# A fused attention and expert layer: x1 put into the first result memory, dense jobs beside the index steps, another order of the last sums

### What does this kernel compute?

```python
x  = layernorm(x + attention(x))              # 8 x 512 tokens of 128, 16 heads of 8, causal, rotary: this is x1
logits = x1 @ gate_weight.T                   # 4096 tokens, 8 experts
scores = softmax(logits, -1).T                # (8, 4096)
vals, idx = top_k(scores.reshape(-1), 8192)   # the 8192 best (expert, token) pairs of all
gate = zeros((8, 4096)).at[idx // 4096, idx % 4096].add(vals)
h  = gelu(einsum('sd,edf->esf', x1, W1) + b1)     # F = 512
y  = einsum('esf,efd->esd', h, W2) + b2
out = einsum('es,esd->sd', gate, y) + gelu(x1 @ Ws1 + bs1) @ Ws2 + bs2
x  = layernorm(x1 + out)
```

### Which lines change?

`accd` begins with x1 (written from `xn` by each batch's DMA) where it began with zeros, so `base_rows` only transposes the shared result; it now stands in the loop of the shared expert, two batches behind. The up products of the first two dense jobs are issued between the first four index steps, and later index steps come two jobs later. Selection and counts are merged into fewer VectorE operations, with bf16 operands for the products over ties. The final accumulating DMAs go by `SUM_ORDER`, batch 7 first; the last dense job, (1, 7), then adds onto `ysh` after both DMAs of its batch. There are six gather buffers, eight before.

```diff
-ROWS_AHEAD = 8
+ROWS_AHEAD = 6
...
                 sp.dma_start(rows[:, :, 0:D], xn[:]).then_inc(xd_out, 16)
+                sp.dma_start(by_row(accd)[:, bass.ds(n * NC, NC), :], xn[:]).then_inc(xd_out, 16)
...
+    SUM_ORDER = (LAST,) + tuple(range(LAST))
...
-            sp.dma_start(xd[TOK:ROWS, :].rearrange("(c p) d -> p c d", p=P), zeros[:, 0:KC, :]).then_inc(pad_out, 16)
+            sp.dma_start(xd[TOK:ROWS, :].rearrange("(c p) d -> p c d", p=P), zeros).then_inc(pad_out, 16)
+            for c in range(0, NCH, KC):
+                sp.dma_start(by_row(acce)[:, c:c + KC, :], zeros[:, :, 0:D]).then_inc(pad_out, 16)
             for sums in (accd, acce):
-                for b in range(NB):
-                    sp.dma_start(by_row(sums)[:, NC * b:NC * (b + 1), :], zeros[:, :, 0:D]).then_inc(pad_out, 16)
-                sp.dma_start(sums[TOK:ROWS, :].rearrange("(c p) d -> p c d", p=P), zeros[:, 0:KC, 0:D]).then_inc(pad_out, 16)
+                sp.dma_start(sums[TOK:ROWS, :].rearrange("(c p) d -> p c d", p=P), zeros[:, :, 0:D]).then_inc(pad_out, 16)
...
-                pool.wait_ge(out_done, ORDER.index((ND - 1, b)) + 1)
+                pool.wait_ge(out_done, ORDER.index((ND - 1 - (b == LAST), b)) + 1)
...
-            early = [b for d, b in ORDER[:-2] if d == ND - 1]
-            last = [b for _, b in ORDER[-2:]]
             pool.wait_ge(added[1], 16 * KC * (NQ // 2))
-            for b in early:
+            for b in SUM_ORDER:
                 sum_odd(b)
             pool.wait_ge(added[0], 16 * KC * (NQ - NQ // 2))
-            for b in early:
-                sum_even(b)
-            for b in last:
-                sum_odd(b)
-            for b in last:
+            for b in SUM_ORDER:
                 sum_even(b)
...
+            def base_copy(t):
+                act.wait_ge(base_tr, t + 1)
+                nc.scalar.activation(ysh[:, t * S:(t + 1) * S], pe_ps[:, 5, :], ACT.Copy).then_inc(base_out, 1)
...
+                if t > 1:
+                    base_copy(t - 2)
...
-                    if tile_at(i) is not None or f % 2 == 0:
+                    if tile_at(i) is not None or f % 2 == 0 or i < 2:
...
-                nc.tensor.matmul(pe_ps[:, 6, NS:2 * NS], before[:], equal[:].rearrange("p e c -> p (e c)"),
-                                 start=True, stop=True, skip_group_check=True).then_inc(eq_sums, 1)
+                ties_in, above_in = (x[:].rearrange("p e c -> p (e c)") for x in (equal, above))
+                nc.tensor.matmul(pe_ps[:, 6, 0:NS], ones_b[:], ties_in, start=True, stop=True)
+                nc.tensor.matmul(pe_ps[:, 6, NS:2 * NS], before_b[:], ties_in, start=True, stop=False, skip_group_check=True)
+                nc.tensor.matmul(pe_ps[:, 6, NS:2 * NS], minus_b[:], above_in, start=False, stop=True,
+                                 skip_group_check=True).then_inc(eq_sums, 1)
 
...
+            def base_rows(t):
+
+                pe.wait_ge(y_shared, t + 1)
+                if t > 0:
+                    pe.wait_ge(base_out, t)
+                for c in range(NC):
+                    at = slice(t * S + P * c, t * S + P * (c + 1))
+                    last = nc.tensor.transpose(pe_ps[:, 5, P * c:P * (c + 1)], ysh[:, at], id_sb)
+                last.then_inc(base_tr, 1)
...
+                if t > 1:
+                    base_rows(t - 2)
...
-
-            def base_rows(t):
-
-                if t == 0:
-                    pe.wait_ge(y_shared, NT)
-                if t > 1:
-                    pe.wait_ge(base_out, t - 1)
-                for c in range(NC):
-                    at = slice(t * S + P * c, t * S + P * (c + 1))
-                    to = pe_ps[:, 5 - t % 2, P * c:P * (c + 1)]
-                    nc.tensor.matmul(to, ysh[:, at], id_sb, start=True, stop=False)
-                    nc.tensor.matmul(to, x1h[:, at], idr[:], start=False, stop=False)
-                    last = nc.tensor.matmul(to, x1l[:, at], idr[:], start=False, stop=True)
-                last.then_inc(base_tr, 1)
+            base_rows(NT - 2)
+            base_rows(NT - 1)
 
...
-                    pe.wait_ge(base_out, NT)
+                    pe.wait_ge(y_shared, NT)
...
+                else:
+                    pe.wait_ge(base_out, NT)
...
-            for q in range(AHEAD):
-                base_rows(2 * q)
-                base_rows(2 * q + 1)
-                ranks(q)
-            for i in range(JOBS + 2):
+            ranks(0)
+            for f in range(NF):
+                up(0, f)
+            ranks(1)
+            for f in range(NF):
+                up(1, f)
+                if f % 2 == 1:
+                    ranks(2 + f // 2)
+            down(0)
+            rows_in(0)
+            for i in range(2, JOBS + 2):
                 if i < JOBS:
                     up(i, 0)
                     up(i, 1)
-                if i > 1:
-                    rows_out(i - 2)
+                rows_out(i - 2)
                 if i < JOBS:
                     up(i, 2)
                     up(i, 3)
-                if AHEAD + i < NQ:
-                    ranks(AHEAD + i)
+                if AHEAD + i - 2 < NQ:
+                    ranks(AHEAD + i - 2)
                 if (q := tile_at(i + 1)) is not None:
                     rows_in(q)
-                if 0 < i <= JOBS:
+                if i <= JOBS:
                     down(i - 1)
...
-                nc.vector.tensor_scalar(hit[:, 0, :], flat, thr[:, 0:1], 0.0, ALU.is_gt, ALU.add, accum_out=count[:, 1:2])\
-                  .then_inc(counted, 1)
+                nc.vector.tensor_scalar(above[:].rearrange("p e c -> p c e"), score[:], thr[:, 0:1], 0.0, ALU.is_gt, ALU.add,
+                                        accum_out=count[:, 1:2]).then_inc(counted, 1)
                 nc.vector.tensor_scalar(equal[:].rearrange("p e c -> p c e"), score[:], thr[:, 0:1], None, ALU.is_equal)\
                   .then_inc(eq_done, 1)
+                nc.vector.tensor_scalar(least[:].rearrange("p e c -> p c e"), score[:], thr[:, 0:1], None, ALU.is_ge)
+                nc.vector.memset(upto[:, 0:1], 0.0)
 
             def select():
 
                 dve.wait_ge(totalled, ROUNDS + 1)
                 nc.vector.tensor_scalar(need[:], pe_ps[:, 7, 1:2], -1.0, float(TOPK), ALU.mult, ALU.add)
                 dve.wait_ge(eq_sums, 1)
-                nc.vector.tensor_tensor_scan(upto[:], ones_row[:], pe_ps[:, 6, 0:NS], 0.0, ALU.mult, ALU.add)
-                dve.drain()
-                nc.vector.tensor_tensor(upto[:], upto[:], pe_ps[:, 6, 0:NS], ALU.subtract)
+                nc.vector.tensor_tensor_scan(upto[:, 1:NS], ones_row[:, 1:NS], pe_ps[:, 6, 0:NS - 1], 0.0, ALU.mult, ALU.add)
                 dve.drain()
                 nc.vector.tensor_tensor(rank[:], upto[:], pe_ps[:, 6, NS:2 * NS], ALU.add)
                 dve.drain()
-                nc.vector.scalar_tensor_tensor(upto[:], rank[:], need[:, 0:1], equal[:].rearrange("p e c -> p (e c)"),
-                                               ALU.is_lt, ALU.mult)
-                dve.drain()
-                nc.vector.tensor_tensor(sel[:, 1:1 + NS].rearrange("p (e c) -> p e c", e=NE),
-                                        hit[:, 0, :].rearrange("p (c e) -> p e c", e=NE),
-                                        upto[:].rearrange("p (e c) -> p e c", e=NE), ALU.add).then_inc(sel_done, 1)
+                nc.vector.scalar_tensor_tensor(sel[:, 1:1 + NS], rank[:], need[:, 0:1], least[:].rearrange("p e c -> p (e c)"),
+                                               ALU.is_lt, ALU.mult).then_inc(sel_done, 1)
...
-            nc.vector.tensor_copy(ncol[:, 0:NS], pe_ps[:, 6, 0:NS])
-            dve.drain()
-            nc.vector.tensor_reduce(nexp[:], ncol[:, 0:NS].rearrange("p (e c) -> p e c", e=NE), AX.X, ALU.add)
+            nc.vector.tensor_reduce(nexp[:], pe_ps[:, 6, 0:NS].rearrange("p (e c) -> p e c", e=NE), AX.X, ALU.add)
...
+                if i == JOBS - 1:
+                    dve.wait_ge(fin_in[LAST], 32)
...
                 steps_of(q)
+                hidden_low((q - 1) // 2, 2 * (q - 1) % NF)
+                hidden_low((q - 1) // 2, 2 * (q - 1) % NF + 1)
                 indices(q)
...
+            for f in (2, 3):
+                hidden_low(1, f)
+            rows_low(0)
+            for i in range(2, JOBS + 2):
+                further = AHEAD + i - 2 < NQ
                 if further:
-                    steps_of(AHEAD + i)
+                    steps_of(AHEAD + i - 2)
                 if i < JOBS:
                     hidden_low(i, 0)
-                if i > 1:
-                    gated(i - 2)
+                gated(i - 2)
                 if i < JOBS:
                     hidden_low(i, 1)
                 if further:
-                    indices(AHEAD + i)
+                    indices(AHEAD + i - 2)
                 if (after_q := tile_at(i + 1)) is not None:
                     rows_low(after_q)
```

More of the change, by code:

```diff
@@ L100 @@
 ROUNDS = 15
+BEYOND = 2.0 * TOK * NE
 TRIES = 4
@@ L357, in dve_norm @@
```

(61 more changed lines are left out.)

### Where does the old version spend its time?

One profiled execution on the slowest core, in us unless ns is written; L12 is line 12 of the kernel. 1 busy time (PEld: TensorE's weight loads), 2 busy tenths in 40 slices (PEclk: granted clock), 3 DMA queues, 4 the chain that ended last, 5 costly groups with the idle time before them and its releaser, 6 DMA issues. The chain is left out here.

```text
span 799.7 us, 15699 instructions
## 1 busy us (share of the span) xinstructions
PE 699.4 (87%) x4617; PEld 496.5 (62%) x4617; DVE 563.8 (71%) x1597; ACT 524.4 (66%) x1078; POOL 461.6 (58%) x662
## 2 busy tenths in 40 slices
PE   4799999999999999999997797898989999999910
PEld 1455665555655556566564675687878888888800
DVE  2777778777787787777773556749887887767635
ACT  1277757667677667676776677426777778888704
POOL 5265646655656456564544756333677776886650
PEclk8799999999999999999998889989999999999965
DMA  3513214225242051321501920171666766777295
GB/s 97 112 34 80 51 38 132 62 50 130 52 125 66 20 158 35 104 72 46 143 5 59 287 98 0 44 295 29 179 171 179 196 148 189 222 181 179 27 183 133
DMA packets 58548, 88.16 MB, mean 110 GB/s; under 512 B 10832, under 2 KB 39632, under 8 KB 53488
## 3 DMA queue, kind: packets, MB, share of 16 engines
q1 hardware_dynamic: 45968, 75.30, 32.5%
q0 software_dynamic: 12512, 12.04, 9.6%
HBM read 53.61 MB, written 21.13 MB: 93 GB/s over the span
## 5 line engine op out<-in xcount | busy, mean ns | idle before, releaser
L628 ACT ACTIVATE pexp<-ps 128x512 f32<-128x512 f32 (+1 forms) x384 | 192.1, 527 | 110.1 <-PE ps L735 108.6
L853 DVE TENSOR_REDUCE rmax<-ps 128x2 f32<-128x256 f32 (+3 forms) x256 | 206.7, 820 | 67.3 <-PE ps L715 49.4
L605 POOL TENSOR_SCALAR_AFFINE_SELECT pexp<-pexp 128x256 f32<-128x256 f32 x256 | 98.6, 409 | 154.4 <-ACT pexp L628 148.3
L735 PE MATMUL ps<-qk,km 128*128 128x512 f32 (+3 forms) x512 | 165.1, 367 | 2.1 <-ACT pexp L628 2.1
L735 PEld LDWEIGHTS ps<-qk,km 128*128 128x128 f32 x512 | 90.1, 189 | 80.5 <-ACT pexp L628 59.6
L1618 DVE TENSOR_TENSOR hl<-h,hh 128x256 fp32r<-128x256 f32 (+1 forms) x180 | 90.1, 516 | 39.1 <-ACT hh L1244 36.5
L749 PE MATMUL ps<-pexp,vaug 128*32 128x512 f32 (+3 forms) x1024 | 97.0, 454 | 3.1 <-POOL pexp L605 3.0
L1130 POOL DMA_INDIRECT xg<-xd,idx x58 | 62.1, 1070 | 48.3 <-DVE idx L1593 33.0
L722 PE MATMUL ps<-km,qk 128*128 128x512 f32 (+1 forms) x256 | 84.6, 412 | 0.0
L1140 POOL DMA_INDIRECT accd<-early_sb,idx x30 | 48.3, 1609 | 29.2 <-DVE early_sb L1628 22.5
L715 PE MATMUL ps<-km,qk 128*128 128x256 f32 (+1 forms) x128 | 54.8, 428 | 0.0
(11 more groups left out here) (245 smaller groups left out, 1670.7 us busy)
## 6 DMA issues: line engine op xcount, KB each, us to landing
w_more<-wd SPq DMA_DIRECT2D x15, 1026.5 KB, 5.3
w_own<-wd SPq DMA_DIRECT2D x14, 1026.5 KB, 5.4
qk<-den SPq DMA_DIRECT2D x96, 128.0 KB, 2.4
wd<-w_own SPq DMA_DIRECT2D x8, 1024.0 KB, 6.4
w_stage<-w SPq DMA_DIRECT2D x18, 256.0 KB, 6.3
dense_w<-wd SPq DMA_DIRECT2D x2, 1026.5 KB, 5.9
xq<-xT SPq DMA_DIRECT2D x8, 256.0 KB, 3.1
xv<-xT SPq DMA_DIRECT2D x8, 256.0 KB, 2.9
```

Of the source, the lines that this page charges most:

```text
L605: nc.gpsimd.affine_select(out=blk, in_=blk, compare_op=ALU.is_ge, fill=0.0, base=0, pattern=[[0, 2], [1, P]], channel_multiplier=-1).then_ ...
L628: nc.scalar.activation(pexp[:, g % 2, u, first:first + width], ps[:, 3 + k, 0:width], ACT.Exp, scale=SCALE).then_inc(b_exp, 1)
L735: last = nc.tensor.matmul(ps[:, 3 + k, at:at + S - P * i], km[:, g, u, P * i:P * (i + 1)], qk[:, g, P * i:S], start=(at == 0), stop=True, ...
L853: nc.vector.tensor_reduce(rmax[:, g % 2, i, 2 * jp:2 * jp + 2], scores, AX.X, ALU.max).then_inc(a_max, 1)
```

### How fast was the old version?

| what | us |
|---|---|
| median of three executions | 798.04 |
| profiled execution, its own time | 801.43 |
| its span in the trace | 799.7 |
| TensorE busy (matmul) | 699.4 (87%) |
| VectorE busy | 563.8 (71%) |
| ScalarE busy | 524.4 (66%) |
| GpSimd busy | 461.6 (58%) |
| share of TensorE in the chain that ended last | 24% |
| share of VectorE in it | 9% |

### Faster or slower?

Change in run time: -0.74%.

The changed kernel takes 792.12 us (median of 14 executions, 790.28 to 794.80) against 798.50 us before, measured beside it: a ratio of 0.9926, 95% interval 0.9913 to 0.9940. It is 6.4 us faster, under half of the 14 us that were forecast.

What follows compares the result with a forecast made beforehand. The prediction took TensorE's base rows to bound the gap, with ScalarE the pace there after the change, and accumulating transfers the end. It summed 12 (13 less 1) + 0 + 1.5, about 14 us, to 784 us, range 778.5 to 790.

Steps and rivals of the forecast that it cites:

- the main mechanism: Between first and last index step: x1 products leave TensorE, and up products of dense jobs 0 and 1 fill that gap.
- What the transposes cost in the shared loop: Shared expert's loop: transposes cost about 0.22 us per pair, so six batches of four take 2.6 us.
- The fused selection gives back about 2 us: Selection chain: one operation over all columns is 0.42 us and four or so leave, giving back about 2 us.
- ScalarE paces the gap: Gap: two dense jobs of eight activations, about 0.7 us apiece, take ScalarE 11 us from about 523.
- lose 1 us to two more index steps: Later jobs: two index steps now fall into them, taking 1 us off the gap's 13 us.
- 1 to 2 us gained at the end: Kernel's end: queue fills earlier; later statistics of batches 0 to 3 take most back, leaving 1 to 2 us gained.
- The 9.41 us: Kernel's end, before the change: six accumulating transfers took 9.41 us, the last ending 5.30 us after its issue.
- The way to the other side: Sparse jobs: index steps starve each of 43 by 0.5 us, giving 806 us; slower by over 1% had chance 0.02.
- 13 gained in the gap: Gap: first sparse job's up product near 536, before behind the down product that ended at 549.6; 13 us.
- 0 up to the first ranks: Shared loop and selection: transposes' 2.6 us against about 2 us given back, together about nothing.

### Why was the prediction wrong?

The direction was right and so was the main mechanism; the size was not: 14 us forecast, 6.4 us measured. Every step of the sum fell short but one: 2.3 us at the end of the kernel, 1.9 us in the shared stage, and 1.4 us in the gap, where the clock was left out.

**The main cause of the measured outcome.** Before the change TensorE spent the stretch from the first index step to the first gathered tile's products (the gap) on base rows and then on two dense jobs, 28.0 us. Now it takes 16.4 us, and but for 0.3 us this is all of the gain. With the dense jobs put back behind the four index steps, and the base rows still out of the stretch, it took 22.9 us and the kernel 797.04 us instead of 792.12. So 5.1 us come from the x1 products and transposes that left, and 6.5 us from the dense jobs standing between the index steps. About 1.8 us of these 6.5, by estimate from the lengths of the same products in the two traces, are TensorE's clock: with the jobs behind the index steps it was at 0.50 from 520 to 535 us. The rest is waits of the index steps that the dense jobs fill. What was forecast beyond the 6.4 us was lost as follows.

**What the transposes cost in the shared loop: the size nearly right, the sum wrong.** The prediction gave 2.6 us for them, as time of TensorE, and set it off against the selection, for nothing in sum. The stage became 2.2 us longer, and with the transposes out of the loop it had its old length again. That the size was near is in part luck, as the cost came another way: VectorE's wait for TensorE's totals in the threshold search went from 9.9 to 12.4 us. And the transposes had a place where they cost nothing. With them behind the loop, ahead of the first index step, that step came no later after the read of the positions (9.27 us in both), and the kernel took 787.96 us, 4.2 us less than as changed. 2.2 of these are the loop.

**The clock: a term that the sum put at nothing.** 1.1 to 1.6 us of the same 4.2 are TensorE's clock; the rest no run assigns. As changed, TensorE is idle for 3.9 us ahead of the first ranks, the granted clock from 520 to 525 us is 0.57, which is mostly the lower of the two levels, 1.2 GHz of 2.4, and the twelve up products of job 0 take 4.65 us. With TensorE at work up to 0.22 us before the ranks the clock is 1.00, and the same twelve take about 2.9 us. The Trainium skill, "TensorE: Matmul & The Clock Gate", in "Part 1: The HAM clock gate", says that the default state is throttled and activity releases the throttle. The trace agrees: the clock fell behind an idle stretch and stayed up where that was filled.

**The fused selection gives back about 2 us: false, it gave 0.3.** Up to the read of the positions it gave nothing: with the transposes out of the loop that stage is 54.52 us, what it was before the fusion. The operations that left the chain were counted (0.42 us each), and from the scan to the read of the positions it does take 2.84 us where it took 3.97. Those that came were not counted. `above` writes by experts now and takes 1.0 us where the flat one took 0.40, `equal` takes 0.96 us where it took 0.46, and the new `least` stands between the product over ties and the scan. From the first comparison to the scan it is 3.62 us, 2.09 before. Kept in float32 it took 3.65 us, and the kernel 792.99 us, so bf16 is not the reason; what is stays open. Behind the positions the shorter row of counts gave 0.3 us.

**ScalarE paces the gap: false, its end is set by VectorE.** The prediction took two dense jobs of eight activations as 11 us of ScalarE from 523 us on and had the first sparse job start 14.6 us after the first ranks. It started after 16.4. ScalarE's sixteen activations ran from 525.1 to 534.7 us, close to the forecast, but the sparse job's up product came at 538.95, behind an operand that VectorE made at 538.27. VectorE has index steps, the low parts of two dense jobs and the dense gates in one row there, and was busy 4.85 us of 5 from 530 to 535. Without the gate operations (a constant in their place) that up product came 4.9 us after the fourth ranks instead of 6.0, the down product of job 1 came 1.1 us sooner too, and the kernel took 790.68 us. With the same operations only moved behind the sparse job's operand, the up product came as soon, but the down product of job 1 did not, and the kernel still took 792.27 us: what counts is the amount of work on VectorE, not its order. The size of 14.6 us was near what comes when the clock stays up, 14.8 us, and with the wrong engine behind it that is luck. What made the 16.4 is the clock. The later stretch, which the forecast had lose 1 us to two more index steps, lost 1.1; with the index steps back in their old jobs it still lost 0.6, so the steps are half of it, and no run separates the rest.

**1 to 2 us gained at the end: false, it lost about 1.** The prediction saw that the new order of the accumulating transfers delays the statistics of batches 0 to 3, and held that this takes most of the gain back. It takes more than all. In the new order the even sum of batch 0 lands as the tenth transfer and not as the seventh, and the statistics of batches 0 to 3 start 20.9 us after the start of the last even scatter instead of 17.0. The transfers as a whole end sooner, but from there on VectorE's own work reaches to the end of the kernel. The last stage took 45.75 us, 44.93 before. With the old order of the sums it took 44.69 us and the kernel 790.42 us, 1.7 less than as changed; that median alone would not settle it, but the six traces with the new order have 45.5 to 46.5 us in this stage and the two with the old one 44.7 and 44.9. The 9.41 us that the prediction read as the time of six transfers is the time of one, from its issue to its landing behind those ahead of it; nothing in the sum hung on it.

**The way to the other side** (starved sparse jobs from six gather buffers and fewer index steps in hand) did not come: TensorE was busy 45.90 us of 50 in the steady stretch, against 46.34.

The forecast's terms were 13 gained in the gap, 1 lost later, 0 up to the first ranks and 1.5 gained at the end, 13.5 in sum. The stages of the two traces give 11.6 gained, 1.1 lost, 1.9 lost and 0.8 lost. These are 1.4, 0.1, 1.9 and 2.3 us less, 5.7 us of the 7.6 us missing; 0.5 is the rounding of the sum to 14, and the other 1.4 us lie between the profiled executions and the medians, and no run assigns them.

### What carries over to other kernels?

Before work is moved off a wait of one engine, list what every engine does in the stretch where it arrives: a gap of one engine can be the full row of another, as here, and then only less work on that row helps. Work that costs little in itself is worth trying where its engine waits anyway, ahead of a burst of products above all: here it cost nothing there and kept the clock up, while the same work in a loop of short round trips delayed the trips. When transfers are put in another order, ask when the engine behind them gets its first input, not only when the last one lands.

### What did the runs show of the hardware that was not expected?

- The granted clock in the first 5 us of the dense jobs was 0.57 after 3.9 us without work on TensorE, and 1.00 after 0.22 us; twelve 128x512 products took 4.65 us and about 2.9 us. With the jobs behind the index steps, where TensorE waits 2.33 us ahead of the second ranks, ranks still took 1.1 us each and the clock was 0.50 up to 535 us. Before the change the base rows had paid this price: their pairs took 0.53 us at 522.52 and 0.27 us from 528.30 on.
- The same code paid a price for the clock that differed from trace to trace: from the first to the second ranks, with job 0's twelve products between them, it took 5.1 to 5.6 us in the five traces with the same code there.
- Comparisons of 256 columns took 0.40 to 0.46 us before. Three in a row that write in the order of experts took 1.00, 0.96 and 1.58 us into bf16, and 0.53, 1.31 and 1.29 us into float32. No run here says why.
- In traces of kernels with identical attention code the shared stage was reached at 453.3 to 457.3 us, so a difference under 4 us between two whole traces is not a reading. Stages inside them agree better where the code is the same, to 0.3 us in the shared stage and 0.4 in the gap, but only to 1.0 us at the end of the kernel.
